# An attention block and a mixture of experts on eight cores: first biases added in PSUM, the middle norm by halves, the last products reordered, a sixth bias written by ScalarE

## The chip, the cores and the metric

The kernel runs on the 8 cores of one Trainium2 chip. Each core works on one batch entry of 256 tokens of 128 channels, with nothing exchanged between cores. The metric is the device time of the slowest core in microseconds (us), lower being better. TensorE (PE) multiplies matrices into PSUM, VectorE (DVE) and ScalarE (ACT) read and write PSUM and SBUF, GpSimd (POOL) works on SBUF only, and SyncE (SP) issues most of the transfers.

## The reference, cut to what matters

```python
h = layernorm(x) * (1 + ca) + sa            # sa, ca, ga, sb, cb, gb from silu(c) @ wmod
x = x + ga * attention(h)
h = layernorm(x) * (1 + cb) + sb
x = x + gb * ffn(h)

def attention(x):                           # 12 layers, 16 heads, no softmax
    for i in range(12):
        q, k, v = split(x @ Wqkv[i].T + bqkv[i])      # the biases are not zero
        att = einsum('bhqd,bhkd->bhqk', q, k) * scale
        x = merge(einsum('bhqk,bhkd->bhqd', att, v)) @ Wproj[i].T + bproj[i] + x
    return x

def ffn(x):                                 # 8 experts, the best 2 of each token
    comb = top2_normalised(softmax(x @ Wg.T))
    for e in range(8):
        a, b = split(x @ W1[e].T + b1[e])             # 256 and 256 columns
        out += ((a * sigmoid(b)) @ Wo.T + bo) * comb[..., e:e + 1]
    return out
```

## The kernel before, in words

Without a softmax the attention is linear, so the kernel never forms the tokens' q, k and v. It takes the first norm `w` of the tokens, forms its Gram matrix, and carries two 128x128 matrices, `t` and `u`, through the twelve layers. In a layer TensorE makes `k` and `gv` from `t` and `u`, then their product `m` (masked to the heads by VectorE), then `s` and `gs`, copied out by ScalarE, and adds their products with the weights to `t` and `u` in PSUM. A layer is one dependent chain over TensorE, VectorE and ScalarE. Only at the end does a product with the norm's transpose give the attention's output per token. Every order is written by hand: each engine has its own program, and semaphores join them.

**The start.** SyncE loads x in two pieces per partition (token t*128 + p), then weights and biases. VectorE takes mean and variance of x, GpSimd the reciprocal root, and VectorE and ScalarE make the two token halves of `w`. TensorE, kept busy with products of ones, forms the column sums (`ones_g`, from a ones matrix) and the Gram matrix. Between the halves it spreads one row of 512 biases (layers 0 and 1, `bkv_rows`) over all partitions (line 359), and ScalarE copies that to `bkv_sb` (L625). `u_shift` (L764) and `u_t` (L768) follow from column sums and Gram matrix, then the first `k` (L777, VectorE adds its bias) and `gv` (L858, the same). In every later layer GpSimd makes the bias tiles of `gv` (L250) and `u` (L257) ahead of need; those of layers 2 to 11 arrive by transfers that spread a row over the partitions.

**The middle norm.** The attention's output of each token half is formed twice, in a bank for ScalarE (`attn_act`, squares with a sum, then a root) and one for VectorE (`attn_dve`, copied to `xc1`). VectorE turns the root into a diagonal matrix (L923), TensorE multiplies the tokens by it, which scales and transposes at once, and VectorE makes the rounded `h_hi` (L928), ScalarE the full `h_t`, and VectorE their difference `h_lo` (L933). GpSimd makes `x1` (L313) beside that. The products with the experts are taken in three parts: high by high, high by low, low by high.

**The router and the units.** The gate's logits go through a dozen small VectorE operations and two sigmoids until `kept`, the weights of the two best experts. Seven experts times two token halves are 14 units, whose results take six PSUM slots in turn. A unit is three matmuls of 512 columns on top of its bias; ScalarE takes the sigmoid (L709), VectorE the gated product `gm` (L950), and GpSimd sums (L322). The bias of a unit is either a matmul of 512 columns, or a copy that ScalarE writes into the slot ahead of the unit (L721) where the unit is in `BY_ACT`. A slot is free when `gm` of six units before is done.

**The end.** The eighth expert is computed turned round (`sig_turned`, `gm_turned`). TensorE transposes the sums, then makes four products with the output weights: first halves of the turned expert, then the main ones, then the second halves of the turned one. VectorE adds them in two steps each, `base` (L1021) and `out_sb` (L1026), and two queues store the halves.

In the views' names digits are left out: `t_t` is `t0_t`, `u_shift` is `u0_shift`, `x` on GpSimd is `x1`, `b_wide` is `b1_wide`. L328 is the helper that every matmul goes through.

Of the kernel before, what the change touches and what calls it, by code (L numbers as in the profile page):

```python
# [7 lines left out]
P = 128  # L8
CORES = 8
ALU = mybir.AluOpType  # L10
ACT = mybir.ActivationFunctionType
# [12 lines left out]
def adaln_attention_moe(nc, x, c_mod, w_layer, b_kv, b_cols, wmod_rest, wg_t, w1_t, b1_sel, wo_t, bo_row, consts, out):  # L24
# [18 lines left out]
    BY_ACT = (6, 7, 9, 11, 13)  # L43

    with ExitStack() as ctx:  # L45
# [13 lines left out]
        mod_bank, ones_g_bank, gram_bank, rows_bank = gq_bank, m_bank, spare_bank, u_bank  # L59
# [12 lines left out]
        def lost(layer):  # L72
# [4 lines left out]
        minus_inv = sb("minus_inv", [P, P])  # L77
# [16 lines left out]
        bkv_sb, bkv_rows = sb("bkv_sb", [P, L, 2 * P]), sb("bkv_rows", [P, 4 * P])  # L94
# [54 lines left out]
        names = """rows_cleared rows_mm wp_in bkv_first_ready x_in c_mod_in wmod_in bcol_in bkv_rows_in bkv_second_in bkv_third_in bkv_in b1_sel_in b1_cols_in b1_wide_in small_in  # L149
            out_stored ones_built neg_half_built fills_built shapes_built mask_step mask_built wide_built  # L150
# [20 lines left out]
        def _(sp):  # L171
# [6 lines left out]
            sp.dma_start(x_sb[:], x.rearrange("(t p) c -> p t c", p=P)).then_inc(S["x_in"], 16)  # L178
# [3 lines left out]
            load_layer(2)  # L182
            load_biases(2, 4, "bkv_second_in")
            load_layer(3)
# [20 lines left out]
            out_v = out.rearrange("(t p) c -> t p c", p=P)  # L205
# [6 lines left out]
        def _(pool):  # L212
# [4 lines left out]
            nc.gpsimd.memset(zeros[:], 0.0).then_inc(S["fills_built"], 1)  # L217
            nc.gpsimd.memset(w[:, :, P:P + 1], 1.0).then_inc(S["wide_built"], 1)
# [44 lines left out]
            pool.wait_ge(S["bkv_first_ready"], 1)  # L263
# [47 lines left out]
            pool.wait_ge(S["xc1_ready"], NT)  # L311
# [14 lines left out]
        def _(pe):  # L326
# [20 lines left out]
            keep_warm(k_bank, UNTIL_W)  # L347
# [17 lines left out]
            mm(k_bank[:, FIRST], t0_t[:], w_sb[:, 0, WK]).then_inc(S["k_done"], 1)  # L365
# [6 lines left out]
            pe.wait_ge(S["bkv_first_ready"], 1)  # L372
# [26 lines left out]
            for layer in range(L):  # L399
                wl = w_sb[:, layer]  # L400

                if layer == 0:
                    pe.wait_ge(S["ones_g_ready"], 1)
# [185 lines left out]
            for t in range(NT):  # L589
                turned_product(0, t)  # L590
# [485 lines left out]
```

## Time and profile before

| | |
|---|---|
| median of 3 runs | 72.01 us (71.91 to 72.07) |
| the profiled execution's own time | 71.9 us |
| its span on the slowest core (core 4) | 70.1 us; the cores lie between 69.5 and 70.1 |
| busy share of the span | TensorE 93%, VectorE 60%, GpSimd 60%, ScalarE 55% |
| chain that ended last, by engine | TensorE 85%, DMA 5%, VectorE 3% |

The span runs from the first to the last instruction, and 1.8 us of the execution lie outside it. A busy TensorE is not TensorE at its peak, since matmuls are pipelined: 128-column matmuls of full precision come in pairs, and most pairs follow each other at a fixed distance. An instruction's row gives its start, its length, and in brackets how long its engine stood idle and what ended that.

### The profile page before, as it was taken

What the parts mean: (1) busy time and instruction counts of PE and PEld (TensorE: products, weight loads), DVE (VectorE), ACT (ScalarE), POOL (GpSimd) and SP (SyncE); (2) the same over time, 40 slices, a digit from 0 to 9 for tenths busy, and PEclk for the clock granted to TensorE, in tenths of its full rate; (3) what the DMA queues carried; (4) which work ended last, traced back from release to release, by engine and by line L of the source; (5) the groups of instructions that cost most, each with busy time, mean ns of one, the idle gap of its engine ahead of it and who ended that gap; (6) DMA issues with size and microseconds to landing.
All of it is one profiled execution on the core that took longest, in us unless ns stands there. A gap on an engine that the chain in (4) does not pass through costs nothing.

```text
span 70.1 us, 1482 instructions; the slowest of 8 cores (69.5 to 70.1 us)
## 1 busy us (share of the span) xinstructions
PE 65.4 (93%) x457; PEld 58.9 (84%) x457; DVE 42.2 (60%) x162; ACT 38.5 (55%) x120; POOL 42.1 (60%) x77
## 2 busy tenths in 40 slices
PE   4996989999999999999999999999999999999950
PEld 4985779999999999999999999889658768889940
DVE  0046185545472828685766858772757999777570
ACT  0654244255344264868685944774982796777400
POOL 6308146057969274999999998398330049995000
PEclk9999999999999999999999999999999999999998
DMA  0889999899999999899730000000000000000002
GB/s 0 178 151 245 255 281 258 234 334 341 375 165 297 299 304 323 270 315 309 276 87 6 0 0 0 0 9 0 0 0 5 0 0 0 0 0 0 9 0 75
DMA packets 5258, 9.46 MB, mean 135 GB/s; under 512 B 1393, under 2 KB 2545, under 8 KB 4994
## 3 DMA queue, kind: packets, MB, share of 16 engines
q1 hardware_dynamic: 4816, 9.15, 46.0%
q10 hardware_dynamic: 434, 0.21, 1.1%
q8 instruction: 4, 0.07, 0.5%
q14 instruction: 4, 0.03, 0.1%
HBM read 9.23 MB, written 0.13 MB: 134 GB/s over the span
## 4 chain that ended last, share of the span: by engine, by line
PE 85%; DMA 5%; DVE 3%; issue 1%; POOL 1%; DVEq 1%; POOLq 0%
PE bank L328 83%; DMA x_sb<-x 5%; PE bank L331 2%; POOL rstd L227 1%; DVE stats L741 1%; DVE u_t L768 1%; DVE u_shift L764 1%; DVEq L45 0%; DVE w L753 0%; DVE base L1021 0%; DVE mean_var L744 0%; DVE var_eps L746 0%; DVE out_sb L1026 0%; DVEq L763 0%; POOLq L230 0%
## 5 line engine op out<-in xcount | busy, mean ns | idle before, releaser
L777 DVE SCALAR_TENSOR_TENSOR k<-bkv_sb,bank 128x128 f32<-128x128 f32 x12 | 3.4, 286 | 10.1 <-PE bank L328 10.1
L254 POOL TENSOR_SCALAR gq_bias<-ones_g,bq_left 128x128 f32<-128x128 f32 x9 | 5.4, 601 | 6.6 <-ACT bq_left_mean L646 6.6
L250 POOL TENSOR_SCALAR gv_bias<-bkv_sb,g_col 128x128 f32<-128x128 f32 x11 | 6.6, 603 | 3.0 <-ACT g_col L630 2.3
L659 ACT ACTIVATE s<-bank 128x128 f32<-128x128 f32 x12 | 3.3, 277 | 9.0 <-PE bank L328 8.9
L257 POOL TENSOR_SCALAR u_bias<-ones_g,beta 128x128 f32<-128x128 f32 x10 | 7.6, 760 | 0.0
L950 DVE SCALAR_TENSOR_TENSOR gm<-bank,kept,sig 128x256 f32<-128x256 f32 x14 | 6.4, 480 | 1.6 <-ACT sig L709 1.5
L328 PE MATMUL bank<-w_sb,tu 128*128 128x128 f32 x44 | 6.9, 275 | 0.0
L328 PE MATMUL bank<-w_sb 128*128 128x256 f32 x22 | 6.6, 381 | 0.0
L328 PE MATMUL bank<-tu,w_sb 128*128 128x128 f32 x42 | 6.5, 275 | 0.0
L709 ACT ACTIVATE sig<-bank 128x256 f32<-128x256 f32 x14 | 5.2, 378 | 2.3 <-PE bank L328 2.3
L328 PEld LDWEIGHTS bank<-w_sb,tu 128*128 128x128 f32 x44 | 6.0, 192 | 0.1
L638 ACT ACTIVATE w_ahead<-bank 128x256 f32<-128x256 f32 x11 | 4.2, 383 | 3.5 <-PE bank L328 3.5
L328 PE MATMUL bank<-w_hi,h_hi 128*128 128x512 f32 x14 | 5.7, 409 | 0.0
L328 PE MATMUL bank<-w_hi,h_lo 128*128 128x512 f32 x14 | 5.6, 402 | 0.0
L322 POOL TENSOR_TENSOR acc<-acc,gm 128x256 f32<-128x256 f32 x8 | 5.6, 733 | 0.0
L328 PEld LDWEIGHTS bank<-tu,w_sb 128*128 128x128 f32 x42 | 5.6, 192 | 0.0
L328 PE MATMUL bank<-gv,k 128*128 128x128 f32 x24 | 5.5, 312 | 0.0
L328 PE MATMUL bank<-w_lo,h_hi 128*128 128x512 f32 x14 | 5.6, 397 | 0.0
L328 PE MATMUL bank<-ones 128*128 128x128 f32 x20 | 4.4, 400 | 1.0 <-POOL ones L213 1.0
L873 DVE TENSOR_TENSOR m<-bank,head_mask 128x128 f32<-128x128 f32 x12 | 3.5, 292 | 2.9 <-PE bank L328 2.9
L284 POOL TENSOR_TENSOR w_lo<-w_sb,w_hi 128x512 fp32r<-128x512 f32 x4 | 5.1, 1270 | 0.0
L651 ACT ACTIVATE w_hi<-w_sb 128x512 fp32r<-128x512 f32 x8 | 5.0, 625 | 0.0
(199 smaller groups left out, 184.4 us busy)
## 6 DMA issues: line engine op xcount, KB each, us to landing
w_sb<-w_layer SPq DMA_DIRECT2D x11, 320.0 KB, 11.1
w_sb<-w_t SPq DMA_DIRECT2D x2, 1024.0 KB, 16.6
bkv_sb<-b_kv SPq DMA_DIRECT2D x2, 512.0 KB, 10.9
b_wide<-b_sel SPq DMA_DIRECT2D x1, 1024.0 KB, 12.8
bkv_sb<-b_kv SPq DMA_DIRECT2D x1, 256.0 KB, 8.4
wmod_sb<-wmod_rest SPq DMA_DIRECT2D x1, 256.0 KB, 18.5
w_sb<-w_layer SPq DMA_DIRECT2D x1, 192.0 KB, 4.6
c_mod_sb<-c_mod ACTq DMA_DIRECT2D x1, 128.5 KB, 3.3
```

The source lines that it names most:

```text
L250: nc.gpsimd.tensor_scalar(gv_bias[:, layer, :], bkv_sb[:, layer, SECOND], g_col[:], None, ALU.mult).then_inc(S["gv_bias_ready"], 1)
L254: nc.gpsimd.tensor_scalar(gq_bias[:, layer, :], ones_g[:], bq_left[:, layer:layer + 1], None, ALU.mult).then_inc(S["gq_bias_ready"], 1)
L257: nc.gpsimd.tensor_scalar(u_bias[:, layer, :], ones_g[:], beta[:, layer:layer + 1], None, ALU.mult).then_inc(S["u_bias_ready"], 1)
L284: nc.gpsimd.tensor_tensor(w1_lo[:, e, :], w1_sb[:, e, :], f32(w1_hi[:, e, :]), ALU.subtract).then_inc(S["low_by_pool"], 1)
L322: nc.gpsimd.tensor_tensor(acc[:, t], before, gm[:, e, t], ALU.add).then_inc(S["acc_step"], 1)
L328: return nc.tensor.matmul(dst, lhs_t, rhs, start=start, stop=stop, skip_group_check=True)
L638: nc.scalar.activation(w_ahead[:, layer % AHEAD, :], spare_bank[:, BOTH], ACT.Copy).then_inc(S["ahead_ready"], 1)
L651: nc.scalar.activation(w1_hi[:, e, :], w1_sb[:, e, :], ACT.Copy).then_inc(S["w1_rounded"], 1)
L709: nc.scalar.activation(sig[:, n % SLOTS, :], unit_slots[:, n % SLOTS, H:H1], ACT.Sigmoid).then_inc(S["sig_ready"], 1)
L777: nc.vector.scalar_tensor_tensor(out=k[:], in0=bkv_sb[:, layer, FIRST], scalar=1.0 / P, in1=k_bank[:, FIRST], op0=ALU.mult, op1=ALU.add).t ...
L873: nc.vector.tensor_tensor(m[:], m_bank[:, FIRST], head_mask[:], ALU.mult).then_inc(S["m_ready"], 1)
L950: nc.vector.scalar_tensor_tensor(out=gm[:, e, t, :], in0=unit_slots[:, n % SLOTS, 0:H], scalar=kept[:, t, e:e + 1], in1=sig[:, n % SLOTS, ...
```

## The change

Four places change, and the results are the same up to rounding.

1. **Start.** The spreading matmul and ScalarE's copy go. The row of layer 0 alone is loaded; its bias on `k` becomes a second matmul into the same bank (a matrix of 1/128 times the row), that on `gv` likewise (with `ones_g`), and VectorE copies both out plainly. Layer 1's biases come by a transfer of their own, put in SyncE's queue ahead of layer 3's weights, which in turn go ahead of the biases of layers 2 and 3. x and the output change their order of tokens to p*2 + t, so that x is one piece of 1 KB per partition.
2. **Middle norm and router.** Roots, reciprocals and diagonals are taken by half; VectorE makes `h_t` too; `hidden_high(1)` is put ahead of the logits; `x1` waits for `h_lo` in place of `xc1`. The router takes both token halves in one operation in most steps.
3. **Units.** Unit 10 joins `BY_ACT`. VectorE puts the two `x1_bo` between its last gated products.
4. **End.** All turned products go ahead of the main ones, and `base` takes the turned part, `out_sb` the main part.

```diff
-    BY_ACT = (6, 7, 9, 11, 13)
+    BY_ACT = (6, 7, 9, 10, 11, 13)
...
-            sp.dma_start(x_sb[:], x.rearrange("(t p) c -> p t c", p=P)).then_inc(S["x_in"], 16)
+            sp.dma_start(x_sb[:], x.rearrange("(p t) c -> p t c", t=NT)).then_inc(S["x_in"], 16)
...
             load_layer(2)
+            load_biases(1, 2, "bkv_first_in")
+            load_layer(3)
             load_biases(2, 4, "bkv_second_in")
-            load_layer(3)
             load_biases(4, 8, "bkv_third_in")
...
-            pool.wait_ge(S["bkv_first_ready"], 1)
+            pool.wait_ge(S["bkv_first_in"], 16)
             for layer in range(1, L):
                 bias_tiles(layer)
...
-            pool.wait_ge(S["xc1_ready"], NT)
+            pool.wait_ge(S["h_lo_ready"], NT)
...
             mm(ones_g_bank[:, FIRST], ones[:], w[:, 0, FIRST], stop=False)
-            gram(0)
-            pe.wait_ge(S["bkv_rows_in"], 16)
-            mm(rows_bank, ones[:], bkv_rows[:]).then_inc(S["rows_mm"], 1)
             pe.wait_ge(S["w1_ready"], 1)
             mm(ones_g_bank[:, FIRST], ones[:], w[:, 1, FIRST], start=False).then_inc(S["ones_g_mm"], 1)
+            gram(0)
             gram(1).then_inc(S["gram_mm"], 1)
...
-            mm(k_bank[:, FIRST], t0_t[:], w_sb[:, 0, WK]).then_inc(S["k_done"], 1)
+            mm(k_bank[:, FIRST], t0_t[:], w_sb[:, 0, WK], stop=False)
+            pe.wait_ge(S["plus_inv_built"], 1)
+            pe.wait_ge(S["bkv_rows_in"], 16)
+            mm(k_bank[:, FIRST], plus_inv[:], bkv_rows[:, FIRST], start=False).then_inc(S["k_done"], 1)
...
-            mm(gv_bank[:, FIRST], u0_t[:], w_sb[:, 0, WV]).then_inc(S["gv_done"], 1)
+            mm(gv_bank[:, FIRST], u0_t[:], w_sb[:, 0, WV], stop=False)
+            pe.wait_ge(S["ones_g_ready"], 1)
+            mm(gv_bank[:, FIRST], ones_g[:], bkv_rows[:, SECOND], start=False).then_inc(S["gv_done"], 1)
...
             for t in range(NT):
                 mm(attn_act[t][:, 0:WIDE], w_t[:, tokens(t)], a[:], start=False).then_inc(S["attn_done"], 1)
-            for t in range(NT):
+                if t == 1:
+                    residual(attn_dve[1], 1)
                 mm(attn_dve[t][:, 0:WIDE], w_t[:, tokens(t)], a[:], start=False).then_inc(S["attn_done"], 1)
...
-            for t in range(NT):
-                turned_product(0, t)
+            for j in range(NJ):
+                pe.wait_ge(S["gm_turned_ready"], j + 1)
+                for t in range(NT):
+                    last = turned_product(j, t)
+            last.then_inc(S["turned_mm"], 1)
             for t in range(NT):
                 pe.wait_ge(S["acc_t_ready"], t + 1)
...
-            act.wait_ge(S["rows_mm"], 1)
-            nc.scalar.activation(bkv_sb[:, 0:2, :], rows_bank.rearrange("p (l c) -> p l c", l=2),
-                                 ACT.Copy).then_inc(S["bkv_first_ready"], 1)
...
+                    if layer == 0:
+                        dve.wait_ge(S["bkv_first_in"], 16)
                     copy_k(layer + 1)
                     copy_gv(layer + 1)
...
             for n in range(SLOTS + 4, UNITS):
                 gate(n)
+                if n >= UNITS - 4 and n % 2 == 0:
+                    t = (n - UNITS + 4) // 2
+                    nc.vector.scalar_tensor_tensor(out=x1_bo[:, t, :], in0=bo_gain[:], scalar=bo_share[:, t:t + 1],
+                                                   in1=x1[:, t, :], op0=ALU.mult, op1=ALU.add).then_inc(S["x1_bo_ready"], 1)
```

On TensorE, between the norm's first half and the product of `gv` and `k` in the first layer, the rows of before are:

```order
L328 MATMUL bank<-w,ones 128x128
L328 MATMUL bank<-w 128x129
L328 MATMUL bank<-bkv_rows,ones 128x512
L328 MATMUL bank<-w,ones 128x128
L328 MATMUL bank<-w 128x129
L328 MATMUL bank<-w_sb,t_t 128x128
L328 MATMUL bank<-t_t,w_sb 128x128
L328 MATMUL bank<-w_sb,u_t 128x128
L328 MATMUL bank<-u_t,w_sb 128x128
L328 MATMUL bank<-t_t,ident 128x128
L328 MATMUL bank<-u_t,ident 128x128
L328 MATMUL bank<-gv,k 128x128
```

And now (the helper's line is L330, since two lines are added above it):

```order
L330 MATMUL bank<-w,ones 128x128 x2
L330 MATMUL bank<-w 128x129 x2
L330 MATMUL bank<-w_sb,t_t 128x128
L330 MATMUL bank<-bkv_rows,plus_inv 128x128
L330 MATMUL bank<-t_t,w_sb 128x128
L330 MATMUL bank<-w_sb,u_t 128x128
L330 MATMUL bank<-bkv_rows,ones_g 128x128
L330 MATMUL bank<-u_t,w_sb 128x128
L330 MATMUL bank<-t_t,ident 128x128
L330 MATMUL bank<-u_t,ident 128x128
L330 MATMUL bank<-gv,k 128x128
```

The 512-column row between the two `w,ones` rows is gone, and two 128-column rows with `bkv_rows` stand behind the products that they add to.

On ScalarE, from the sigmoids of units 5 and 6 to that of unit 13, before (`b_wide` rows write a bias, `sig` rows take a unit's sigmoid):

```order
L709 ACTIVATE sig<-bank 128x256 x2
L721 ACTIVATE bank<-b_wide 128x512
L709 ACTIVATE sig<-bank 128x256 x2
L721 ACTIVATE bank<-b_wide 128x512
L709 ACTIVATE sig<-bank 128x256 x2
L721 ACTIVATE bank<-b_wide 128x512
L709 ACTIVATE sig<-bank 128x256 x3
```

And now:

```order
L700 ACTIVATE sig<-bank 128x256 x2
L712 ACTIVATE bank<-b_wide 128x512
L700 ACTIVATE sig<-bank 128x256
L712 ACTIVATE bank<-b_wide 128x512
L700 ACTIVATE sig<-bank 128x256
L712 ACTIVATE bank<-b_wide 128x512
L700 ACTIVATE sig<-bank 128x256 x2
L712 ACTIVATE bank<-b_wide 128x512
L700 ACTIVATE sig<-bank 128x256 x3
```

One more bias stands between the sigmoids of units 7 and 8.

On VectorE, from the attention's copies to the last step ahead of the router, before:

```order
L918 COPY xc<-bank 128x130 x2
L920 RECIPROCAL rstd<-std 128x2
L923 TENSOR_SCALAR rstd_diag<-ident,rstd 128x128 x2
L928 TENSOR_SCALAR h_hi<-bank,one_cb,mod 128x128 x2
L933 TENSOR_TENSOR h_lo<-h_t,h_hi 128x128 x2
L960 MAX largest<-bank 128x8 x2
```

And now:

```order
L909 COPY xc<-bank 128x130
L911 RECIPROCAL rstd<-std 128x1
L913 TENSOR_SCALAR rstd_diag<-ident,rstd 128x128
L909 COPY xc<-bank 128x130
L911 RECIPROCAL rstd<-std 128x1
L913 TENSOR_SCALAR rstd_diag<-ident,rstd 128x128
L918 TENSOR_SCALAR h_hi<-bank,one_cb,mod 128x128
L920 TENSOR_SCALAR h_t<-bank,one_cb,mod 128x128
L918 TENSOR_SCALAR h_hi<-bank,one_cb,mod 128x128
L920 TENSOR_SCALAR h_t<-bank,one_cb,mod 128x128
L924 TENSOR_TENSOR h_lo<-h_t,h_hi 128x128 x2
```

Each half now has its own reciprocal and diagonal behind its copy, and `h_t` stands between the two `h_hi`.

## Rows read from the trace of the kernel before

**Rows 1.** Chain that ended last: start us, length us, what, how many
```profile
9.36 36.12 PE bank L328 x292
```

**Rows 2.** Cores: span and mean granted clock
```profile
core 0: 69.5 us, clock 1.000
...
core 4: 70.1 us, clock 0.997
```

**Rows 3.** Timeline, core 4: start us, length us, engine, line, operation, [idle before <-releaser]
```profile
4.36 0.49 DVE L741 BATCH_NORM_STATS2 stats<-x_sb 128x6 f32<-128x128 f32 x2 [4.36 <-DMA x_sb<-x]
...
6.70 0.46 PE L328 MATMUL bank<-w,ones 128*128 128x128 f32 x2 [0.70 <-DVE w L753]
...
7.22 1.02 PE L328 MATMUL bank<-bkv_rows,ones 128*128 128x512 f32 x2
...
8.08 0.39 PE L328 MATMUL bank<-w,ones 128*128 128x128 f32 x2
...
8.30 0.39 PE L328 MATMUL bank<-w 128*128 128x129 f32 x2
...
8.57 0.35 DVE L764 TENSOR_SCALAR u_shift<-bank,shift 128x128 f32<-128x128 f32 x1 [1.62 <-PE bank L328]
...
8.96 0.28 ACT L628 ACTIVATE ones_g<-bank 128x128 f32<-128x128 f32 x1
...
8.96 0.35 DVE L768 SCALAR_TENSOR_TENSOR u_t<-bank,one_ca,u_shift 128x128 f32<-128x128 f32 x1
...
9.36 0.49 PE L328 MATMUL bank<-w_sb,u_t 128*128 128x128 f32 x2 [0.23 <-DVE u_t L768]
...
10.38 0.46 PE L328 MATMUL bank<-gv,k 128*128 128x128 f32 x2
```

**Rows 4.** Timeline of core 0, statistics of x
```profile
3.81 0.49 DVE L741 BATCH_NORM_STATS2 stats<-x_sb 128x6 f32<-128x128 f32 x2 [3.81 <-DMA x_sb<-x]
```

**Rows 5.** Timeline of core 2, first matmul of the norm
```profile
6.57 0.46 PE L328 MATMUL bank<-w,ones 128*128 128x128 f32 x2
```

**Rows 6.** DMA issues: KB each, median us from issue to landing
```profile
c_mod_sb<-c_mod ACTq DMA_DIRECT2D x1, 128.5 KB, 3.3
...
x_sb<-x SPq DMA_DIRECT2D x1, 128.0 KB, 3.5
```

**Rows 7.** Timeline, core 4, second layer's biases
```profile
11.69 0.61 POOL L250 TENSOR_SCALAR gv_bias<-bkv_sb,g_col 128x128 f32<-128x128 f32 x1 [0.64 <-DMA bkv_sb<-b_kv]
...
12.99 0.29 DVE L777 SCALAR_TENSOR_TENSOR k<-bkv_sb,bank 128x128 f32<-128x128 f32 x1 [1.23 <-PE bank L328]
```

**Rows 8.** Timeline, core 4, middle norm and router
```profile
50.15 1.20 POOL L313 TENSOR_SCALAR x<-xc 128x128 f32<-128x128 f32 x2 [1.33 <-DVE xc L918]
...
51.25 0.73 DVE L928 TENSOR_SCALAR h_hi<-bank,one_cb,mod 128x128 fp32r<-128x128 f32 x2 [0.41 <-PE bank L328]
...
52.66 0.58 PE L328 MATMUL bank<-wg_sb,h_t 128*128 128x8 f32 x4
...
55.61 2.05 DVE L950 SCALAR_TENSOR_TENSOR gm<-bank,kept,sig 128x256 f32<-128x256 f32 x5
```

**Rows 9.** Timeline, core 4, around unit 10's bias
```profile
59.57 0.39 ACT L709 ACTIVATE sig<-bank 128x256 f32<-128x256 f32 x1 [0.55 <-PE bank L328]
...
59.85 0.60 ACT L721 ACTIVATE bank<-b_wide 128x512 f32<-128x512 f32 x1
...
60.07 0.39 PE L328 MATMUL bank<-b_parts,sel_r 128*128 128x512 f32 x1
...
60.29 0.39 PE L328 MATMUL bank<-w_hi,h_hi 128*128 128x512 f32 x1
```

**Rows 10.** Timeline, core 4, a small VectorE product beside GpSimd
```profile
60.46 0.75 DVE L1000 TENSOR_TENSOR turned_share<-kept,inv 128x2 f32<-128x2 f32 x1
```

**Rows 11.** Timeline, core 4, the end
```profile
66.97 0.61 PE L328 MATMUL bank<-wo_gain,gm_turned 128*128 128x128 f32 x4
...
67.46 0.61 DVE L1026 SCALAR_TENSOR_TENSOR out_sb<-bank,turned_share,base 128x128 f32<-128x128 f32 x2
```

More of the change, by code:

```diff
@@ L537, in _ @@
             pe.wait_ge(S["h_hi_ready"], 2)
+            hidden_high(1)
             pe.wait_ge(S["h_ready"], 2)
@@ L596, in _ @@
                 last.then_inc(S["main_mm"], 1)
-            pe.wait_ge(S["gm_turned_ready"], 2)
-            for t in range(NT):
-                turned_product(1, t).then_inc(S["turned_mm"], 1)
         @block.scalar
@@ L961, in _ @@
             after_noted()
-            for t in range(NT):
-                nc.vector.tensor_scalar(below[:, t, :], logits(t), largest[:, t, 0:1], None,
-                                        ALU.subtract).then_inc(S["below_ready"], 1)
+            nc.vector.tensor_tensor(below[:], both_logits, each(largest[:, :, 0:1]),
+                                    ALU.subtract).then_inc(S["below_ready"], 1)
+            noted(nc.vector.tensor_tensor(equal[:], both_logits, each(largest[:, :, 1:2]), ALU.is_equal))
+            noted(nc.vector.tensor_tensor(over[:], both_logits, each(largest[:, :, 1:2]), ALU.is_gt))
             dve.wait_ge(S["small_in"], 64)
-            for t in range(NT):
-                noted(nc.vector.tensor_scalar(over[:, t, :], logits(t), largest[:, t, 1:2], 2.0 * E, ALU.is_gt, ALU.mult))
-                noted(nc.vector.scalar_tensor_tensor(out=equal[:, t, :], in0=logits(t), scalar=largest[:, t, 1:2],
-                                                     in1=rank[:], op0=ALU.is_equal, op1=ALU.mult))
             after_noted()
-            noted(nc.vector.tensor_tensor(order[:], over[:], equal[:], ALU.add))
+            noted(nc.vector.tensor_tensor(equal[:], equal[:], each(rank[:].rearrange("p (o e) -> p o e", o=1)), ALU.mult))
+            after_noted()
+            noted(nc.vector.scalar_tensor_tensor(out=order[:], in0=over[:], scalar=2.0 * E, in1=equal[:], op0=ALU.mult,
+                                                 op1=ALU.add))
             dve.wait_ge(S["sig_scores"], 2)
@@ L980, in _ @@
             after_noted()
-            for t in range(NT):
-                noted(nc.vector.scalar_tensor_tensor(out=kept[:, t, :], in0=order[:, t, :], scalar=order_top[:, t, 1:2],
-                                                     in1=score[:, t, :], op0=ALU.is_ge, op1=ALU.mult))
+            noted(nc.vector.tensor_tensor(kept[:], order[:], each(order_top[:, :, 1:2]), ALU.is_ge))
+            after_noted()
+            noted(nc.vector.tensor_tensor(kept[:], kept[:], score[:], ALU.mult))
             after_noted()
@@ L1001, in _ @@
             gate(SLOTS + 3)
-            for n in range(SLOTS + 4, UNITS):
-                gate(n)
             after_noted()
@@ L1006, in _ @@
             dve.wait_ge(S["x1_ready"], NT)
-            for t in range(NT):
-                nc.vector.scalar_tensor_tensor(out=x1_bo[:, t, :], in0=bo_gain[:], scalar=bo_share[:, t:t + 1],
-                                               in1=x1[:, t, :], op0=ALU.mult, op1=ALU.add).then_inc(S["x1_bo_ready"], 1)
+            for n in range(SLOTS + 4, UNITS):
+                gate(n)
+                if n >= UNITS - 4 and n % 2 == 0:
+                    t = (n - UNITS + 4) // 2
+                    nc.vector.scalar_tensor_tensor(out=x1_bo[:, t, :], in0=bo_gain[:], scalar=bo_share[:, t:t + 1],
+                                                   in1=x1[:, t, :], op0=ALU.mult, op1=ALU.add).then_inc(S["x1_bo_ready"], 1)
             dve.wait_ge(S["b1_cols_in"], 16)
```

77 lines of the change are left out of this document (34 added, 43 removed).

## The prediction

> **What bounds the kernel now.** I read the chain that ended last first. One piece of it, 292 matmuls in a row over 36.12 us from 9.36 on, is the twelve layers [rows 1]. The change leaves the steps of layers 1 to 11 alone, so this piece should move as a whole: whatever comes out ahead of 9.36 should come out of the end too. The cores confirm that. On core 0 the statistics of x start at 3.81 [rows 4], on core 4 at 4.36 [rows 3], 0.55 us later, and their spans are 69.5 and 70.1 us [rows 2]. So I read the timeline piece by piece for what waits last: the start up to the first product of `gv` and `k`, the middle norm up to the first gated product, the units, and the end.
>
> In the start the reader is to see TensorE itself in the way [rows 3]. From 7.22 to 8.08 it spreads the 512 biases, while the second half of the column sums, which `u_shift` needs, stands behind that at 8.08. The product of `gv` and `k` comes at 10.38, 3.68 us after the norm's first matmul at 6.70.
>
> **The change, part by part.**
>
> *The start: 0.81 us less.* I lay the new order from the same 6.70. A pair of 128-column matmuls takes 0.22 us of TensorE (8.08 to 8.30), and the first two pairs together 0.52 (6.70 to 7.22), so a pair after a pause takes 0.30 [rows 3]. The second column sum starts at 7.00 in place of 8.08; ScalarE makes its operand while VectorE makes that of the first. The Gram pairs follow at 7.22 and 7.44. `u_shift` starts 0.49 after its matmul (8.08 to 8.57) and takes 0.35: 7.49 to 7.84. `u_t` needs the second Gram pair as well, 7.44 + 0.49 = 7.93, and ends at 8.28 (0.35). Until then TensorE makes the first `k`, its bias and `q` (7.66 to 8.32). Before, `u_t` ended at 9.31 and TensorE went on at 9.36; now at 8.33. From there to `gv`,`k` it took 1.02 (9.36 to 10.38); the new bias matmul on `gv` adds a pair, 1.24, so 9.57 against 10.38. The two bias pairs together cost 0.44, the first hidden in the wait for `u_t`, the second on the path. `ones_g`, which the second now needs, is ready 0.32 after `u_shift` (0.04 and 0.28), at 8.16, ahead of 8.63. If that cover were gone, `gv` would wait for ScalarE, at most 0.28. VectorE's two plain copies replace operations of the same size and lie beside TensorE's last two pairs. ScalarE's copy of 512 columns was not on the path once `k` waited for nothing else. Bounds: 0.53 (TensorE waits that whole 0.28) to 0.89 (no pause at `u_t`, 0.08 less).
>
> *x in one piece per partition: 0.2 less.* x and `c_mod` have nearly the same bytes, 128.0 and 128.5 KB, but x goes in 256 pieces of 512 B and `c_mod` in 128 of 1,028 B; they land after 3.5 and 3.3 us [rows 6]. As 128 pieces I expect x to land like `c_mod`, 0.2 sooner. Core 2 limits what that is worth: its first norm matmul stands at 6.57 with no idle time before it [rows 5], so TensorE, fed by `c_mod`, is what it waits for, and core 2 gains only what `c_mod` gains by fewer pieces beside it. Core 4 can fall 0.13 before core 2 is the last. Bounds: 0 to 0.55 (core 0's lead). I take 0.2. The Trainium skill, "DMA: Bandwidth & Descriptors", Specifications, puts the smallest transfer for line rate at 512 B, by which x would gain nothing and the sum would be 70.8; the two landing times speak against it weakly, since the queues differ.
>
> *Layer 1's biases by a transfer: 0.* The transfer takes the place in the queue of the 256 KB of layers 2 and 3, for which GpSimd waited until 11.69 [rows 7]; it has half the bytes. `k` of layer 1 at 12.99 moves to about 12.0 and needs the transfer alone; `gv` 0.23 later needs a GpSimd tile of 0.61 behind it, and `u` 0.4 after that a second tile. Landing at 11.0 all are in time; landing at 11.6 the last tile ends at 12.9, 0.3 late. Behind GpSimd's wait there stand the tiles of all later layers, but the next are due a layer later. Layer 3's weights move ahead, and the displaced biases are due a layer later too. Bounds 0 to +0.3; I take 0, since half the bytes should not take as long.
>
> *The middle norm and router: 0.* Taking halves can win at most VectorE's idle time ahead of `h_hi`, 0.41 [rows 8]. But TensorE has four bias matmuls and one moved pair between the attention and the first diagonal product, which hold that product where it was. Then VectorE makes four h pieces instead of two: at 0.73 for two [rows 8], from 51.25, they end near 52.7, and the logits stood at 52.66. `hidden_high(1)` ahead of them may add 0.1 or 0.2, and the batched router, with fewer and wider small operations, may take as much off the 2.95 us from the logits to the first `gm` at 55.61 [rows 8]. TensorE saves idle time here, since `hidden_high(1)` fills its wait, but that is given back: the biases of units 6 and 7 wait for `gm` 0 and 1, so the units go by 55.61. `x1` moves off the diagonals; that cover is not needed, since the h pieces bind. Bounds: -0.4 to +0.6 (a rival below).
>
> *Unit 10's bias by ScalarE: 0.22 less.* The bias matmul that goes is the row at 60.07; the unit's first product follows at 60.29, so it holds TensorE for 0.22 [rows 9]. ScalarE's write of a bias takes 0.60. It goes ahead of unit 8's sigmoid, where ScalarE stands idle for 0.55 waiting for TensorE [rows 9], so it fits to within 0.05. VectorE and the next biases follow unit 8's sigmoid as before. Without that gap it would cost its 0.60 and the gain would be gone; bounds 0 to 0.22.
>
> *The end: 0.05 less.* Before, the last TensorE group runs from 66.97 to 67.58, and VectorE's two `out_sb` from 67.46 to 68.07 [rows 11]: VectorE ends 0.49 after TensorE, because its four additions come in a row. Now two of them come while the main products run, and only one, about 0.34, follows the last matmul, with about 0.1 to see it: 0.44. Number and length of the products are unchanged. The two `x1_bo` between gated products end before the turned parts. Bounds 0 to 0.15.
>
> *The sum.* 0.81 + 0.2 + 0.22 + 0.05 = 1.28 us. The profiled execution took 71.9 us for a span of 70.1 us, 0.1 below the median of 72.01 of the runs shown; 71.9 - 1.28 = 70.6 us, span 68.8.
>
> **The rivals.**
>
> *Start gain partly lost.* The transfer of layer 1's biases lands as late as the larger one did; `u` of layer 1 is 0.3 late: 70.9 us. For it: its rows are as many, only shorter. Against: half the bytes.
>
> *The halves pay.* The first diagonal product comes early enough for `h_hi` to gain most of its 0.41: 70.3 us. For it: that idle time is real. Against: TensorE's biases in between.
>
> *GpSimd holds the router up.* `x1`, two operations in 1.20 us [rows 8], now runs beside the router. A product of two columns that should be among the shortest took 0.75 us while GpSimd summed [rows 10]. One such wait of up to one GpSimd operation, 0.60, in the router moves `gm` by that: 71.2 us. For it: that row. Against: by my times `x1` would be over as the router's products of two SBUF operands begin. The Trainium skill, "SBUF — State Buffer", Who interferes with whom, says that a VectorE instruction with two SBUF inputs contends with a GpSimd one that reads SBUF, and the later one is held; the trace agrees in that row of 0.75.
>
> *Slower.* The same transfer of layer 1's biases is stretched by the weights in flight beside it. Each us after about 12.0 then costs a us, since `k` of layer 1 waits and the whole of [rows 1] with it. It decides from a landing at 13.3, 12.0 + 1.28: then no gain is left, and at 13.6 the time is 72.2. Against: the transfer twice its size in its place was there by 11.69.
>
> **How the numbers follow.** Forecast 0.55, 70.6 us (its own range 70.3 to 70.9); halves pay 0.15, 70.3 and below; start partly lost 0.12, 70.9; router held 0.13, 71.2; slower or none 0.05. A measurement of this kernel tells a change from none at about 0.2%, 0.14 us. Only the last case gives no gain: faster 0.95, within 0.2% 0.02, slower 0.03. The range must reach 71.2 on one side, and on the other x's larger bound with part of the halves, 70.6 - 0.35 - 0.25 = 70.0.
>
> **What would show each step.** After: 2.9 us from the norm's first matmul to `gv`,`k`; statistics of x near 4.15 or earlier on all cores; GpSimd's first `gv_bias` starting before 11.5 and VectorE's `k` of layer 1 without a wait for a transfer; 2.95 us from logits to `gm`, and TensorE idle before units 6 and 7; no bias matmul for unit 10 and no wait for ScalarE there; VectorE's last operation within 0.45 of the last matmul. The prediction is wrong if layers 0 to 2 show a wait for a transfer, or if the first `gm` moves by more than 0.3 against the end of the layers.

## The result, and the profile after

The changed kernel took 71.46 us (median of 4 runs, 71.03 to 73.71; the profiled one 71.68 with a span of 70.0) against 72.04 us before; its ratio to the kernel before is 0.989, interval 0.985 to 0.993. It is faster, by 0.58 us where 1.28 were forecast, and 71.46 lies outside the range of 70.0 to 71.2. Ratios compare undisturbed executions and are left out where one die (cores 0 to 3 or 4 to 7) ran at a lower granted clock throughout, while spans of cores are counted over all executions, without the dies on which two cores or more show a lower clock, so that an execution with a single late core stays in.

The spans by core come first (profiled execution after):

```profile
core 0: 69.2 us, clock 1.000
core 1: 69.2 us, clock 0.998
core 2: 68.5 us, clock 1.000
core 3: 68.7 us, clock 1.000
core 4: 68.6 us, clock 1.000
core 5: 68.6 us, clock 1.000
core 6: 70.0 us, clock 1.000
core 7: 68.5 us, clock 1.000
```

Before, cores 0 and 4 stood at 69.5 and 70.1 [rows 2]. Five cores now stand at 68.5 to 68.7, the forecast span of 68.8 or better. The slowest, which is the one that counts, stands at 70.0. So the gain was made on most cores, and one lost it. That is not all that is missing: in the two executions in which no core was that late, at 71.23 and 71.03 us, the slowest core still stood at 69.5 and 69.3. The chain that ended last, of core 6 (start, length, what), names the place:

```profile
3.12 9.17 DMA bkv_sb<-b_kv
12.49 0.63 POOL gv_bias L252
```

The timeline of core 6 after shows the transfer of layer 1's biases being issued, and layer 1 waiting for it; in brackets stands the idle time before an operation, and what ended it.

```profile
3.12 0.43 SPq L176 DMA_DIRECT2D bkv_sb<-b_kv  x1
...
12.31 0.29 DVE L768 SCALAR_TENSOR_TENSOR k<-bkv_sb,bank 128x128 f32<-128x128 f32 x1 [2.00 <-DMA bkv_sb<-b_kv]
...
12.49 0.62 POOL L252 TENSOR_SCALAR gv_bias<-bkv_sb,g_col 128x128 f32<-128x128 f32 x1 [5.91 <-DMA bkv_sb<-b_kv]
...
13.21 0.29 DVE L775 TENSOR_TENSOR gv<-bank,gv_bias 128x128 f32<-128x128 f32 x1 [0.61 <-POOL gv_bias L252]
```

The same operations on core 2:

```profile
9.96 0.64 POOL L252 TENSOR_SCALAR gv_bias<-bkv_sb,g_col 128x128 f32<-128x128 f32 x1 [3.65 <-DMA bkv_sb<-b_kv]
11.42 0.29 DVE L768 SCALAR_TENSOR_TENSOR k<-bkv_sb,bank 128x128 f32<-128x128 f32 x1 [1.31 <-PE bank L330]
11.63 0.28 DVE L775 TENSOR_TENSOR gv<-bank,gv_bias 128x128 f32<-128x128 f32 x1
```

On core 2 GpSimd's tile is ready well ahead of `gv`, and `k` waits for TensorE alone. On core 6 the transfer, issued at 3.12, lands at 12.3 and releases `k` and GpSimd, and `gv` waits for GpSimd's tile of 0.62 behind that. From the `gv,k` pair of layer 0 to that of layer 1 it is 4.67 us there against 3.41 on core 2: 1.26 us lost, the whole forecast gain.

The table by stretches shows what the transfer did (busy time of TensorE, its weight loads, VectorE, ScalarE and GpSimd, then granted clock, DMA busy share, GB/s), core 6 first, then core 2:

```profile
6.00:8.00 2.00, 2.00 (x17) 1.86 (x17) 1.31 (x6) 0.79 (x5) 0.52 (x2) 1.00 1.01 233
8.00:10.00 2.00, 2.00 (x17) 1.90 (x16) 1.18 (x7) 0.17 (x3) 0.00 (x0) 1.00 1.02 98
```

```profile
6.00:8.00 2.00, 2.00 (x18) 1.87 (x17) 1.25 (x6) 0.69 (x5) 0.31 (x1) 1.00 1.04 274
8.00:10.00 2.00, 2.00 (x17) 1.90 (x16) 1.38 (x6) 0.27 (x1) 0.04 (x1) 1.00 0.97 304
```

From 8 to 10 us core 6's DMA engines are as busy as core 2's (1.02 and 0.97) and move a third (98 and 304 GB/s). In the trace's records of packets, the 128 of 1,024 B of this transfer took 289 ns each on core 6 and 46 to 74 ns on the seven other cores.

The start, on core 4 after, answers to [rows 3]:

```profile
3.67 0.49 DVE L732 BATCH_NORM_STATS2 stats<-x_sb 128x6 f32<-128x128 f32 x2 [3.67 <-DMA x_sb<-x]
...
6.01 0.68 PE L330 MATMUL bank<-w,ones 128*128 128x128 f32 x4 [0.19 <-DVE w L744]
...
8.00 0.39 PE L330 MATMUL bank<-bkv_rows,ones_g 128*128 128x128 f32 x2
...
8.89 0.43 PE L330 MATMUL bank<-gv,k 128*128 128x128 f32 x2
```

From the norm's first product to `gv,k` it is 2.88 us, 3.68 before, 2.87 forecast. On core 0 it is later by another cause:

```profile
5.48 0.29 DVE L744 TENSOR_SCALAR w<-xc,rstd 128x128 f32<-128x128 f32 x1 [0.62 <-POOL rstd L229]
5.59 1.06 PE L330 MATMUL bank<-ones 128*128 128x128 f32 x4
...
6.45 0.82 PE L330 MATMUL bank<-w,ones 128*128 128x128 f32 x4
```

`w` is ready at 5.77, but TensorE still makes the spare products that keep it busy. Its passes (single matmuls, two to a pair) stand 213 ns apart there where core 4's are 111 apart, and it takes `w` at 6.45.

In the layers VectorE lost time that nothing in the change announces (core 4 after, layer 3):

```profile
18.49 0.29 DVE L784 TENSOR_TENSOR tu<-bank,beta_mean 128x128 f32<-128x128 f32 x1
18.98 0.29 DVE L790 TENSOR_TENSOR tu<-bank,u_bias 128x128 f32<-128x128 f32 x1 [0.20 <-issue]
```

The second follows the first by 0.49 us, in other layers by 0.22, and waits for nothing in the profile. It is so on all eight cores: from the `gv,k` pair of layer 2 to that of layer 4 it is 6.55 us, 6.35 before. A second such place is in the router (core 4 after):

```profile
52.78 0.17 DVE L964 TENSOR_TENSOR equal<-equal,rank 128x16 f32<-128x16 f32 x1
53.18 0.18 DVE L966 SCALAR_TENSOR_TENSOR order<-over,equal 128x16 f32<-128x16 f32 x1 [0.23 <-DVE equal L964]
```

0.40 us from one to the next, where 0.21 would do, as a run below shows. The end, on core 4, answers to [rows 11]:

```profile
65.01 1.06 PE L330 MATMUL bank<-wo_gain,acc_t 128*128 128x128 f32 x8
...
65.81 0.72 DVE L1023 SCALAR_TENSOR_TENSOR out_sb<-bank,inv,base 128x128 f32<-128x128 f32 x2
```

VectorE ends 0.46 behind TensorE: 66.53 and 66.07.

### The profile page after: what moved, and what is told of

Same layout as the page of the kernel before. It is cut to its first block, busy times and chain, and to the rows that moved or that the text cites. A ratio compares the mean times of both kernels' runs of the same rounds, so it can differ in the third digit from the quotient of the medians.

```text
span 70.0 us, 1485 instructions; the slowest of 8 cores (68.5 to 70.0 us)
## 1 busy us (share of the span) xinstructions
PE 65.1 (93%) x458; PEld 59.5 (85%) x458; DVE 43.0 (61%) x163; ACT 37.6 (54%) x119; POOL 42.0 (60%) x78
## 3 DMA queue, kind: packets, MB, share of 16 engines
HBM read 9.36 MB, written 0.13 MB: 136 GB/s over the span
## 4 chain that ended last, share of the span: by engine, by line
PE 71%; DMA 13%; DVE 5%; SPq 3%; issue 2%; POOL 1%; ACT 1%; DVEq 0%; POOLq 0%; ACTq 0%
PE bank L330 69%; DMA bkv_sb<-b_kv 13%; PE bank L333 2%; SPq L173 1%; DVE out_sb L1023 1%; POOL gv_bias L252 1%; ACT bank L712 1%; DVE gm L941 1%; SPq L180 1%; SPq L179 1%; DVE base L1017 1%; SPq L178 1%; DVE gv L775 0%; DVE largest L955 0%; DVE order_top L973 0%
## 5 line engine op out<-in xcount | busy, mean ns | idle before, releaser
L330 PE MATMUL bank<-w_sb,tu 128*128 128x128 f32 x44 | 6.9, 275 | 0.0
L330 PE MATMUL bank<-tu,w_sb 128*128 128x128 f32 x42 | 6.8, 279 | 0.0
L330 PE MATMUL bank<-w_sb 128*128 128x256 f32 x22 | 6.6, 381 | 0.0
L330 PE MATMUL bank<-gv,k 128*128 128x128 f32 x24 | 5.5, 310 | 1.2 <-DVE gv L775 1.1
L330 PEld LDWEIGHTS bank<-w_sb,tu 128*128 128x128 f32 x44 | 6.0, 192 | 0.1
L330 PE MATMUL bank<-w_hi,h_hi 128*128 128x512 f32 x14 | 5.9, 422 | 0.2 <-ACT bank L712 0.2
L330 PEld LDWEIGHTS bank<-tu,w_sb 128*128 128x128 f32 x42 | 5.7, 192 | 0.1
L330 PE MATMUL bank<-w_lo,h_hi 128*128 128x512 f32 x14 | 5.6, 396 | 0.0
L330 PE MATMUL bank<-w_hi,h_lo 128*128 128x512 f32 x14 | 5.5, 402 | 0.0
L330 PE MATMUL bank<-ones 128*128 128x128 f32 x20 | 4.4, 400 | 1.0 <-POOL ones L214 1.0
## 6 DMA issues: line engine op xcount, KB each, us to landing
w_sb<-w_layer SPq DMA_DIRECT2D x11, 320.0 KB, 10.2
```

The source lines that it names most:

```text
L330: return nc.tensor.matmul(dst, lhs_t, rhs, start=start, stop=stop, skip_group_check=True)
```

## The experiments

Theory A: the start's gain is lost where layer 1's bias transfer is late, on another core from run to run. Its rivals: the place of the core decides (B); x and TensorE's slow passes decide (C). Theory D speaks of VectorE's stall alone.

**again**: the changed kernel, unaltered.

> The changed kernel once more, unaltered. Theory A (the gain of the start is lost on single cores, where the broadcast of layer 1's biases lands late: 12.3 us on core 6 of the first profile, 9.4 to 11.3 us on the seven others): spans of 68.4 to 68.9 us on most cores and 69.2 to 70.2 us on one to three others, a median near 71.3 us, ratio 0.985 to 0.992; which core is late changes from run to run. Theory B (a place in the die or an order of instructions makes the late core): core 6 late again, at 69.9 to 70.1 us.

Measured: ratio 0.993 (0.988 to 0.998). Of 12 executions 10 had a core at 70.0 us or more, and seven of the eight cores took that part; the median of all 12 is 72.21 us. In the profile core 3 is late, not core 6: its packets took 209 ns each, `k` of layer 1 waited 1.70 us for the transfer, and layer 1 came 4.37 us behind layer 0. B falls. Counting cores, a late one being more than 0.8 us above the median of its row:

| kernels | cores | median span, us | over 0.8 us above the median |
|---|---|---|---|
| before, four sessions | 412 | 69.90 | 11 (2.7%) |
| changed (first runs and again) | 128 | 69.00 | 18 (14%) |
| layer 1 from a row (bias1_rows, rows_2) | 88 | 69.10 | 2 (2.3%) |
| the same, VectorE shifted (best1, both_2) | 80 | 69.00 | 2 (2.5%) |
| the same, unit 10 by TensorE (both_u10_pe) | 48 | 69.10 | 2 (4%) |
| the same, VectorE shifted twice (aligned) | 48 | 68.80 | 7 (15%) |

If each core is late in 14% of cases, all eight are on time in 0.86^8, 30% of executions; they were in 4 of the changed kernel's 16. The last row warns that the transfer is not the only way to a late core: aligned does not have it. What the late cores of the row kernels waited for is known for two, in the profiles of both_2 and aligned below.

**bias1_rows**: layer 1's biases from a row, in the place of the two spare products.

```diff
-            load_biases(1, 2, "bkv_first_in")
...
-            keep_warm(q_bank, UNTIL_W)
+            pe.wait_ge(S["bkv_rows_in"], 16)
+            mm(u_bank[:, 0:2 * P], ones[:], bkv_rows[:, 2 * P:4 * P]).then_inc(S["rows_mm"], 1)
...
+            act.wait_ge(S["rows_mm"], 1)
+            nc.scalar.activation(bkv_sb[:, 1, :], u_bank[:, 0:2 * P], ACT.Copy).then_inc(S["bkv_first_ready"], 1)
```

> Layer 1's biases come from a row again: both rows land by the ScalarE queue, a product with a tile of ones spreads layer 1's over the partitions in the place of the two spare products that end the warm-up (the same 0.45 us of TensorE), and ScalarE copies it; the 128 KB broadcast goes. Theory A: no wait for a transfer in layer 1 on any core, the gv,k pair of layer 1 3.41 us behind that of layer 0 on every core (4.67 on core 6 of the changed kernel, 3.68 on core 1), slowest core about 69.2, median 70.6 to 70.9 us, ratio 0.981 to 0.984. Theory C (the slowest core is set by x landing late and by TensorE's slow passes ahead of the norm, not by the biases): same median as the changed kernel, 71.2 to 71.5 us.

Measured: 70.97 us, ratio 0.984 (0.981 to 0.987), beside again at 0.993 on the same chip. Layer 1 follows layer 0 by 3.41 us on all eight cores, slowest core 69.1. On core 6:

```profile
7.98 0.62 POOL L251 TENSOR_SCALAR gv_bias<-bkv_sb,g_col 128x128 f32<-128x128 f32 x1 [1.38 <-ACT g_col L630]
```

GpSimd waits for ScalarE's `g_col`, no longer for a transfer. A holds, and C falls as the cause of the late cores in the profiles of after and again. On core 0 of this profile it was the next broadcast, of layers 2 and 3, whose packets were slow (284 ns each): it ended at 13.9, in a place with a layer more of slack, and cost 0.24 us.

**bias1_early**: the transfer one place earlier.

```diff
-            load_layer(2)
             load_biases(1, 2, "bkv_first_in")
+            load_layer(2)
```

> The changed kernel with the broadcast of layer 1's biases issued ahead of layer 2's weights instead of behind them. The late transfer spent 209 to 358 ns per packet where the others spent 45 to 74, over about 4.5 us from its first packet. Theory A1 (slow packets come with this transfer itself, 128 readers of one row of 1 KB, wherever it stands): slow cores are as frequent (about one in ten), the transfer starts some 0.7 us earlier, so a late core loses 0.3 to 0.6 us instead of 1.2; no core over 69.9 but for that; median 71.0 to 71.2 us. Theory A2 (it is slowed by what stands beside it in the queue, layer 2's and 3's weights): its frequency changes much, to none or to one in three. In both layer 2's weights land 0.5 to 0.7 us later, 10.2 to 10.5 us, in time for about 11 us.

Measured: 72.53 us, no ratio. One of eight cores in the profile had slow packets again (core 6, 290 ns each). The transfer landed at 11.0 there, about in time; but what stands behind it in the queue did not (core 6, TensorE):

```profile
10.41 0.39 PE L330 MATMUL bank<-gq,m 128*128 128x128 f32 x2
12.18 0.67 PE L330 MATMUL bank<-w_sb 128*128 128x256 f32 x2 [1.39 <-DMA w_sb<-w_layer]
```

Layer 1 came 5.03 us behind layer 0, worse than before the move. One slow core of eight fits A1's frequency, but eight cores are too few to tell that from A2's one in three. A1's price does not fit: the slow transfer holds up layer 2's weights, and I had costed only the biases.

**old_x** and **x_alone**: x and the output in the old layout in the changed kernel; the new layout alone in the kernel before. The edit is shown as x_alone makes it, old_x is its reverse, and the two lines of the output change likewise.

```diff
-            sp.dma_start(x_sb[:], x.rearrange("(t p) c -> p t c", p=P)).then_inc(S["x_in"], 16)
+            sp.dma_start(x_sb[:], x.rearrange("(p t) c -> p t c", t=NT)).then_inc(S["x_in"], 16)
```

> The changed kernel with x and the output laid out as before (two pieces of 512 B per partition). By the prediction it costs 0.2 us (0 to 0.55). By the trace after, stats of x began at 3.33 to 4.06 us (median 3.6) where it was 3.81 to 4.36 before (median 4.2): if the layout did that, stats fall back to about 4.2 on the median core and every core ends 0.4 to 0.6 us later, less where TensorE's slow passes or the bias transfer hid x; median 71.7 to 71.9 us. If another thing did it, for instance fewer transfers ahead, stats stay at 3.6 and the time stays at 71.3.

> The kernel before with nothing but the new layout of x and the output (one piece of 1 KB per partition instead of two of 512 B). By the prediction 0.2 us less (0 to 0.55): 71.85 us, ratio 0.997. By the stats of x, median 4.2 us in the profile before, 3.9 with the old layout in the changed kernel, 3.6 with the new one: 0.3 us earlier, of which TensorE's late passes swallow a part; ratio 0.994 to 0.998. If a core's slowest landing decides, nothing: 0.999 to 1.001.

Measured: old_x 71.99 us, ratio 0.989 (0.984 to 0.994), no worse than the changed kernel; its stats begin at 3.82 to 4.55, median 3.9, against 3.6 in after. That difference alone says little, since single profiles of kernels with the new layout have medians from 3.6 to 4.1. The median core of old_x ends at 69.05, against 69.00 in again. x_alone took 73.14 us (73.18 for the kernel before beside it), no ratio; on cores 4 to 7 the median core went from 69.90 to 69.70, and the median of the slowest of these four stayed at 70.2. So the layout gives a median core 0.05 to 0.2 us and nothing that the slowest core shows. What swallows x's earlier landing are TensorE's slow passes: on core 4 of x_alone stats begin at 3.46 and the norm's first product comes 2.97 later, where 2.34 is needed.

**no_filler**: the spare products between modulation and norm left out.

```diff
-WARM_UP, UNTIL_W = 8, 2
+WARM_UP, UNTIL_W = 8, 0
```

> The changed kernel without the two products of ones by ones that TensorE makes between the modulation's products and the norm's (the result is the same). In 48 core profiles of six runs TensorE's passes change from 213 to 111 ns apart anywhere between 3.9 and 7.3 us; where that comes late, the fillers run until 6.45 us and the norm's first product waits for them though its input is there. If that is what swallows x's earlier landing, the norm's first product comes 2.3 to 2.4 us behind the first stats on every core (up to 3.1 now), and the median core ends 0.15 to 0.25 us earlier. Rival: without them the passes become faster only later, the norm stage grows beyond the 2.83 to 3.16 us of now to 3.3 or more, and cores end 0.2 to 0.5 us later.

Measured: 72.99 us, no ratio. The norm's first product now comes 2.33 to 2.34 behind the stats on all eight cores, but two cores pay for it (core 1):

```profile
8.21 0.63 PE L330 MATMUL bank<-w_sb,t_t 128*128 128x128 f32 x2
...
10.24 0.39 PE L330 MATMUL bank<-u_t,w_sb 128*128 128x128 f32 x2
```

Pairs still take 0.63 at 8.21 and 0.39 only from 10.2; the norm stage took 4.53 and 4.61 us on these two cores. The rival won: the spare products earn their time. Three of these eight cores also had the slow transfer. On one of them, core 3, it cost twice: TensorE stood idle for `gv`, and then the granted clock fell.

```profile
14.15 0.46 PE L330 MATMUL bank<-gv,k 128*128 128x128 f32 x2 [1.58 <-DVE gv L775]
...
16.03 0.64 PE L330 MATMUL bank<-gq,m 128*128 128x128 f32 x2
...
20.39 0.39 PE L330 MATMUL bank<-gq,m 128*128 128x128 f32 x2
```

In the trace's records the clock of this core is 0.50, the 1.2 GHz level, from 15.20 to 18.61, and pairs take 0.64 there. Layer 2 came 4.82 us behind layer 1, against 3.25 on core 4 of after: 1.57 us more, on top of the 1.72 that layer 1 was late.

**dve_shift**: one wait of VectorE more at the start.

```diff
+            dve.wait_ge(S["bcol_in"], 16)
             dve.wait_ge(S["k_done"], 1)
```

> One wait of VectorE more, for a transfer that landed long before, ahead of layer 0's k: it shifts every later instruction of VectorE by one place in the program. In the changed kernel VectorE loses 0.26 us ahead of tu of layer 3 on every core looked at, with nothing there to wait for, and TensorE 0.16 us. Theory D (the stall belongs to a place in VectorE's stream of instructions, and the change, which has one instruction fewer ahead of it, moved it from a hidden place to an open one): the gv,k pair of layer 4 comes 6.4 us behind that of layer 2 instead of 6.55, and every core ends 0.16 us earlier; median about 0.15 us under the changed kernel. Rival: the stall belongs to the work of layer 3 (GpSimd's or SP's), stays, and nothing changes but 0.02 us.

Measured: 72.36 us (median of 12), ratio 0.988 (0.985 to 0.991). Layer 2 to layer 4 takes 6.35 us on all eight cores, 6.55 or 6.56 on seven of again. On core 4:

```profile
18.78 0.29 DVE L784 TENSOR_TENSOR tu<-bank,beta_mean 128x128 f32<-128x128 f32 x1
19.00 0.29 DVE L790 TENSOR_TENSOR tu<-bank,u_bias 128x128 f32<-128x128 f32 x1
...
52.59 0.17 DVE L961 TENSOR_TENSOR over<-bank,largest 128x16 f32<-128x16 f32 x1
53.23 0.17 DVE L965 TENSOR_TENSOR equal<-equal,rank 128x16 f32<-128x16 f32 x1 [0.47 <-DVE over L961]
53.44 0.17 DVE L967 SCALAR_TENSOR_TENSOR order<-over,equal 128x16 f32<-128x16 f32 x1
```

The stall in layer 3 is gone, and the one in the router sits one instruction earlier and is longer. From layer 4 to the end it is 0.17 us more (46.64 against 46.47, medians of eight cores), which gives nearly all of it back. In the trace's list the two stalls stand 128 VectorE instructions apart. In the kernel before no stall of this size stands at the second of these places: its 188th VectorE instruction in the list, an `equal` at 54.24, follows the one ahead of it by 0.13, as its neighbours do.

**best1**, **both_2** and **rows_2**: both repairs (layer 1's biases from a row, and VectorE's instructions shifted by one wait), twice, and the first repair alone again beside the second time.

> Both repairs together: layer 1's biases from the row (as bias1_rows) and VectorE's instructions shifted by one place (as dve_shift). If the two add up, every core ends 0.17 to 0.2 us ahead of bias1_rows (68.9 there on the median core): median core 68.75, slowest core about 69.0, time 70.8 us, ratio 0.981 to 0.983, and no late core. If the shifted stall only lands at another open place, it stays at 70.95.

> The kernel with both repairs (layer 1's biases from a row, VectorE's instructions shifted by one place) once more, beside bias1_rows in the same stretch of chip time, since the first time one die of the chip ran at a lower clock throughout. If the repairs add up: 0.17 to 0.2 us under rows_2, on every core 6.35 us from the gv,k pair of layer 2 to that of layer 4 where rows_2 has 6.55; time 70.7 to 70.8 us, ratio 0.981 to 0.983. If the start's spread between cores swallows it: equal to rows_2.

> The kernel with layer 1's biases from a row once more, for comparison: median core 68.95 us, no core over 69.4 us in an undisturbed die, time 70.9 to 71.0 us, ratio 0.983 to 0.985.

Measured: best1 72.50 us, no ratio; on cores 4 to 7 a median core of 68.95, none over 69.4. both_2 71.33 us, ratio 0.987 (0.984 to 0.990); rows_2 71.30, ratio 0.990 (0.986 to 0.994): equal. Layer 2 to 4 is 6.35 us on seven cores of both_2 and about 6.55 in rows_2, layer 4 to the end 46.66 and 46.48 (medians of eight cores): the stall moved. rows_2 came out less good than bias1_rows (0.984), with stats of x at 4.28 and 4.53 on two cores and TensorE's passes slow until 7.2 on two; no core of it was more than 0.1 us late at layer 1. The late core in the profile of both_2, core 6 at 70.7, waited for no transfer in its layers: its stats began at 4.58 and TensorE's passes were slow until 9.3, so Theory C's cause makes late cores too, where it comes.

**both_u10_pe**: both repairs, unit 10's bias by TensorE again.

```diff
-    BY_ACT = (6, 7, 9, 10, 11, 13)
+    BY_ACT = (6, 7, 9, 11, 13)
```

> Both repairs, and unit 10's bias by a product of TensorE again, as before the change. The prediction gave that edit 0.22 us; the trace after shows 0.17 us from the first gm to the end for it and the tail together, for which 0.27 was forecast. If unit 10's bias is worth its product: 0.22 us over both_2 on every core, ratio 0.984 to 0.986. If VectorE or ScalarE hold these units instead: 0 to 0.1 us over it.

Measured: 71.41 us, ratio 0.988 (0.984 to 0.992), not told apart from both_2 by its time. In the trace it is: layer 4 to the end takes 46.86 us (median of eight cores) against 46.66 in both_2, so the edit is worth 0.20.

**aligned**: both_2 with six more waits of VectorE ahead of the middle norm.

```diff
+            for _ in range(6):
+                dve.wait_ge(S["bcol_in"], 16)
             dve.wait_ge(S["mod2_copied"], 1)
```

> both_2 with six more waits of VectorE, all on a transfer that landed long before, ahead of the middle norm, where VectorE stands idle. Counting all its instructions in the trace, VectorE stalls ahead of its 59th and of its 187th instruction in every kernel with the change, 128 apart. One more instruction at the start made the first stall hidden, and put the second ahead of the router's equal product (0.37 us instead of 0.20), so both_2 gained nothing over rows_2. With six more between, the 187th is the first of the router's maxima, for which VectorE waits some 0.3 us anyway. Theory D (the stall belongs to the count of instructions): 6.35 us from the gv,k pair of layer 2 to that of layer 4, and 46.3 to 46.4 us from there to the end instead of 46.65; every core 0.3 us under both_2 and 0.35 under rows_2: median core 68.7, time 70.8 to 71.0 us, ratio 0.981 to 0.985. Rival (the stall belongs to the router's small operations): 46.65 and no gain.

Measured: 6.35 us from layer 2 to 4, and 46.23 to 46.35 from there to the end on all eight cores, about 0.38 less than both_2. In the router of core 0:

```profile
52.76 0.17 DVE L970 TENSOR_TENSOR equal<-equal,rank 128x16 f32<-128x16 f32 x1
52.97 0.17 DVE L972 SCALAR_TENSOR_TENSOR order<-over,equal 128x16 f32<-128x16 f32 x1
```

`equal` to `order` is 0.21, and no operation of the router stalls. Theory D holds, with the exception named under dve_shift. The median core stands at 68.80 (48 cores), 1.1 us under the kernel before, the best of all. The time does not follow: 71.9 us over its six executions, ratio 0.985 (0.981 to 0.989), with 7 of 48 cores late. In the profile it is core 4, and the cause another transfer, that of layer 1's weights:

```profile
10.64 0.67 PE L329 MATMUL bank<-w_sb 128*128 128x256 f32 x2 [1.03 <-DMA w_sb<-w_layer]
```

Whether the other six had that cause is not known.

## Why the prediction was wrong, step by step

**The step that failed is "Layer 1's biases by a transfer: 0", bounds 0 to +0.3.** It measured 1.26 us on core 6 of after. In 7 of the 48 core profiles of kernels with that transfer (after, again, dve_shift, old_x, bias1_early, no_filler) its packets took 209 to 411 ns instead of 46 to 142, and layer 1 was 0.8 to 1.8 us late. I had reasoned from bytes (half of them, so not later) and from one core's landing. On most cores that holds: on the seven others of after the transfer lands at 9.4 to 11.2. But the time is that of the slowest of eight cores, and the change moved a transfer with a rare slow case to a place with little slack. Before, the broadcast in that place was due a layer later, and all eight cores of the profile before reach layer 1 in 3.44 us.

The slower rival named the late transfer, at 0.05, but its price was wrong too. It counted from about 12.0, when `k` needs the transfer, and set the point of decision at a landing of 13.3. On core 6 a landing at 12.3 already cost 1.26, since `gv` waits for GpSimd's tile of 0.62 behind the landing: the loss begins at 11.0, the landing that the prediction's own paragraph on this transfer had called in time. Why the packets are slow, and so whether the weights in flight beside them stretch them, as the rival had it, is open. The prediction's own sign of being wrong, layers 0 to 2 waiting for a transfer, came.

**The start, 0.81**: right where TensorE's passes are fast in time (2.87 or 2.88 us on four of the eight cores, 3.68 before); up to 3.18 where they are not (again).

**x, 0.2**: the stats came 0.6 us earlier (median 4.2 to 3.6), how much of it by the layout is not shown, and the layout brings a median core 0.05 (old_x) to 0.2 us (x_alone), the slowest nothing. The limit that I read on core 2 [rows 5], TensorE on the way to the norm, is what holds it where the passes are slow. The Trainium skill, "DMA: Bandwidth & Descriptors", Specifications, has 512 B as enough for line rate; the trace agrees on the rate (28 to 36 ns on a core for a piece of 512 B in before and old_x, 57 to 96 for 1,024 B in after and again).

**The middle norm and router, 0**: 9.88 us from the last `gv,k` to the first `gm` on core 4 before, 9.92 after. The 0 came out by luck, as three effects cancel: up to the router's first maximum it takes 0.10 more, the batched router is 0.26 shorter from there to `gm` (2.33 to 2.07, aligned), and VectorE's stall takes 0.20 of that back (2.27 after). The sign is that of the halves rival, but the router's operations make it, not the halves. The rival of GpSimd and `x1` did not come: from the logits to `gm` it is 2.81 us, 2.95 before.

**A term that the sum lacked**: VectorE's stall in layer 3, 0.20 us on every core, against my sentence that the chain of layers moves as a whole [rows 1]. The change leaves one VectorE instruction fewer ahead of it, and one more (dve_shift) takes the stall out of layer 3 again. The Trainium skill, "Runtime: NRT & Kernel Launch", Instruction fetch mechanics, describes engines that load their instructions in blocks of 256 by DMA, at a cost that is mostly hidden. Here the distance is 128 and VectorE's idle time 0.20 to 0.47 us. That the stall is such a load was not shown. That it moves with the count of instructions was, twice; what hides it in the kernel before was not.

**Unit 10, 0.22**: 0.20. **The end, 0.05**: VectorE ends 0.46 behind TensorE, 0.44 forecast, 0.49 before.

On a median core over all executions the change is worth 0.90 us (69.90 to 69.00), 0.38 under the forecast 1.28. The stall is 0.20 of that; that the other 0.18 is mostly x's landing, which TensorE's slow passes swallow, is argued and not shown. In the time, 71.46 against 70.6, the late transfer accounts for about 0.5 (70.97 in bias1_rows), the stall for 0.20 at most, and where the rest went was not traced. No run's median reached 70.6.

## What to carry to other kernels

A kernel on eight cores is as fast as its worst core: cost a transfer that is moved nearer to its use by its slowest landing over many cores and executions, and leave it the slack that its slow case needs (here 0.8 to 1.8 us), or make its data from a row that is there anyway. When an engine's instruction count changes ahead of a tight stretch, look in the trace for operations that wait for nothing; a few waits put where the engine is idle can move such a stall out of the way. And compare cores one by one: the median core shows what an edit is worth, the slowest what it risks.

## What the runs showed of the hardware that was not expected

- A broadcast of one row of 1 KB to 128 partitions runs at a quarter of its rate or less on about one core in seven (7 of 48), with its DMA engines shown as busy as ever, and holds up what stands behind it in its queue. In the row kernels the first broadcast has packets of 2,048 B; they took 284 ns on one core profile of 48 (core 0 of bias1_rows) and 84 to 200 on the others. Why is open.
- VectorE stalls for 0.20 to 0.47 us at instructions that stand 128 apart in the trace's list of them.
- TensorE's passes go from 213 to 111 ns apart between 3.9 and 7.3 us in most core profiles, 9.5 us at the latest where TensorE has a product ahead of the norm's (core 6 of both_2), and 10.1 and 10.2 us on two cores without one. The views print a granted clock of 1.00 ahead of that, but only because the trace has no record of the clock there: its records begin where the passes change (at 9.36 on core 6 of both_2, whose passes are 213 apart until 9.3 and 111 from 9.5). Where a record does say 0.50, the 1.2 GHz level, on core 3 of no_filler from 15.20 to 18.61, the passes are 213 apart, and 111 on both sides of it. By that distance the slow passes of the start are at the 1.2 GHz level too.
- In 8 of 316 executions of a core with the broadcast kernels a single core showed a granted clock of 0.976 or 0.977 and a span of 71.8 to 73.2 us; in 412 of the kernel before and 264 of the row kernels there was none. None of the eight was profiled. But core 3 of no_filler, at 0.976 and 72.0 us, was: TensorE stood idle from 12.57 to 14.15 for the late biases, and the clock fell to 0.50 from 15.20 to 18.61, which alone makes that mean. (It is not among the eight, as cores 0 and 1 of its die fell to 0.81 from about 19.5 on.) Core 5 of that profile stood idle for 1.66 us in the same place and kept 1.00, so the wait does not always bring the fall. That the eight had this cause fits and is not shown.
